# Convolution and states ahead of the Toeplitz products, and stores on GpSimd's queue

### What does this kernel compute?

```python
xn = layernorm(x)                                   # x: 16 x 2048 x 1024
x1, x2 = split(xn @ in_proj_w.T + in_proj_b, 2)     # 2048 channels each
u = silu(causal_conv4(x1, conv_w) + conv_b)         # 4 taps, each channel by itself
dt = exp(log_dt); dA = exp(dt * exp(A_log)); dB = dt * B     # 16 states a channel
h[t] = dA * h[t-1] + dB * u[t]; y[t] = sum_n(C * h[t])
s = (y * silu(x2)) @ out_proj_w.T + out_proj_b
hid = silu(xn @ w_gate.T / 127) * (xn @ w_up.T / 127)        # 3072 wide
out = x + s * silu(hid @ w_down.T / 127)
```

### Which lines change?

In each stage, the first convolution unit (in stage 7 the first states product) is issued before the Toeplitz product, which so far came first. The stores of x1 and of the gated tile move from SyncE's queue to GpSimd's, where they follow the loads of certain slabs. The early feed-forward slabs are taken as gate, up, gate, up rather than gate, gate, up, up.

```diff
-    early = [(what, 1, mh, p) for mh in range(NHX) for what in ("gate", "up") for p in range(2)]
+    early = [(what, 1, mh, p) for mh in range(NHX) for p in range(2) for what in ("gate", "up")]
...
+        def store_x1(e, i, h):
+            if h == 0:
+                e.wait_ge(zero_done, 2)
+                e.wait_ge(act_evac, taken["x1", i, NP - 1])
+            for k in range(4 * h, 4 * h + 4):
+                lo = XH * h + 512 * (k % 4) + 1
+                e.dma_start(out=x1_dr[i, :, k, :, :].rearrange("d g t -> g d t"),
+                            in_=x1_of(i)[:, lo:lo + XU]).then_inc(x1_out[2 * (i % 2) + h], 16)
+
+        def store_yt(e, i):
+            e.wait_ge(gate_done, i + 1)
+            e.dma_start(out=xg_dr[i], in_=yt[:]).then_inc(xg_out, 16)
...
         def sync_program(e):
...
                     load_e(i + 2)
-                    store_x1(i + 2, 0)
                 if i + 1 < NI:
                     load_x1r(i + 1, 7)
                 if i + 2 < NI:
-                    store_x1(i + 2, 1)
-                if i >= 1:
-                    e.wait_ge(gate_done, i)
-                    e.dma_start(out=xg_dr[i - 1], in_=yt[:]).then_inc(xg_out, 16)
-                if i + 2 < NI:
                     for k in range(NRP):
                         load_x1r(i + 2, k)
...
         def gpsimd_program(e):
...
+            x1_behind = {("x1", 3): 0, ("x2", 0): 1, ("up", 1, 0): NI - 2, ("x2", NI - 3): NI - 1}
+            x1_behind.update((("x2", i + 1), i + 2) for i in range(NI - 4))
+            yt_behind = {("up", 1, 0): NI - 5, ("gate", 1, 2): NI - 4, ("gate", 1, 4): NI - 3,
+                         ("up", 1, 5): NI - 2, ("up", 1, 8): NI - 1}
+            yt_behind.update((("x2", i + 1), i - 1) for i in range(1, NI - 4))
             for w in range(49, first + 4):
                 load_slab(w)
+                if slabs[w] in x1_behind:
+                    for h in range(2):
+                        store_x1(e, x1_behind[slabs[w]], h)
+                if slabs[w] in yt_behind:
+                    store_yt(e, yt_behind[slabs[w]])
...
         def tensor_program(e):
...
                 for st in range(8):
-                    if more or st < 7:
-                        toeplitz(*next_toep(i, st))
                     for k in range(2):
                         if more and k < len(units(st)):
                             conv(i + 1, units(st)[k])
+                        if more and st == 7:
+                            states(i + 1, k)
+                        if k == 0 and (more or st < 7):
+                            toeplitz(*next_toep(i, st))
                         if more and k == 1 and st < 7:
                             u_transpose(i + 1, units(st)[0])
                         if more and k == 1 and st in (5, 6):
                             w_transpose(i + 1, st - 5)
-                        if more and st == 7:
-                            states(i + 1, k)
                         if at[st, k][0] in ("x1", "x2"):
                             in_proj(at[st, k])
                         else:
```

More of the change, by code:

```diff
@@ L438, in sync_program @@
             load_e(1)
[L440 to L447, removed]
             def load_x1r(i, k):
@@ L457, in load_x1r @@
                                 in_=x1_dr[i, :, k].rearrange("d g t -> d (g t)")[:, tap:tap + 4 * XU - 3]).then_inc(x1r_in[n % NRP], 16)
-            store_x1(0, 0)
-            store_x1(0, 1)
             e.wait_ge(gemm_done, no["f2", 0, 7, 1] + 1)
@@ L463, in sync_program @@
                 load_x1r(0, k)
-            store_x1(1, 0)
-            store_x1(1, 1)
             for k in range(NRP, 8):
@@ L481, in sync_program @@
                 if i + 2 < NI:
-                    store_x1(i + 2, 1)
-                if i >= 1:
-                    e.wait_ge(gate_done, i)
-                    e.dma_start(out=xg_dr[i - 1], in_=yt[:]).then_inc(xg_out, 16)
-                if i + 2 < NI:
                     for k in range(NRP):
                         load_x1r(i + 2, k)
-            e.wait_ge(gate_done, NI)
-            e.dma_start(out=xg_dr[NI - 1], in_=yt[:]).then_inc(xg_out, 16)
             e.wait_ge(xg_out, 16 * NI)
```

### What does the profiler show before the change?

One profiled execution on the slowest core, in us unless ns is written; L12 is line 12 of the kernel. 1 busy time (PEld: TensorE's weight loads), 2 busy tenths in 40 slices (PEclk: granted clock), 3 DMA queues, 4 the chain that ended last, 5 costly groups with the idle time before them and its releaser, 6 DMA issues.

```text
span 1997.4 us, 40607 instructions; the slowest of 8 cores (1972.2 to 1997.4 us)
## 1 busy us (share of the span) xinstructions
PE 1934.6 (97%) x15360; PEld 898.7 (45%) x15360; DVE 910.1 (46%) x819; ACT 662.6 (33%) x1003; POOL 163.0 (8%) x292
## 2 busy tenths in 40 slices
PE   5999999999999999999899999999999999999998
PEld 2544444444444444444444444444444444444443
DVE  6852003777778787778773210122101221026565
ACT  3651224656665566555432211122111121100000
POOL 1113100000000000000002310122100110000000
PEclk9999999999999999999999999999999999999999
DMA  8989644666676666666726960477602454058993
GB/s 221 222 158 156 105 98 110 135 150 163 168 170 165 159 154 169 151 146 160 163 49 116 153 99 27 90 114 116 113 34 51 75 79 103 32 159 242 266 265 114
DMA packets 142393, 270.60 MB, mean 135 GB/s; under 512 B 20352, under 2 KB 75904, under 8 KB 140160
## 3 DMA queue, kind: packets, MB, share of 16 engines
q1 hardware_dynamic: 78656, 164.17, 31.1%
q0 software_dynamic: 47616, 75.52, 26.1%
q10 hardware_dynamic: 15936, 28.32, 4.1%
HBM read 281.46 MB, written 61.96 MB: 172 GB/s over the span
## 4 chain that ended last, share of the span: by engine, by line
PE 89%; DMA 4%; SPq 3%; issue 2%; DVE 1%; ACT 1%; DVEq 0%; ACTq 0%
PE ps_g L634 32%; PE ps_g L623 20%; PE ps_g L731 17%; PE ps_g L818 6%; PE ps_y L818 6%; PE ps_y L663 2%; DMA x1r<-x_dr 2%; DMA xin<-x 2%; PE ps_y L716 2%; PE ps_y L709 2%; PE ps_t L650 2%; SPq L456 1%; SPq L446 1%; PE ps_y L672 1%; PE ps_y L680 1%
## 5 line engine op out<-in xcount | busy, mean ns | idle before, releaser
L634 PE MATMUL ps_g<-xnt,wsl 128*128 128x512 bf16 x3072 | 677.5, 382 | 12.0 <-DVE x1h L1086 5.2
L623 PE MATMUL ps_g<-xnt,wsl 128*128 128x512 bf16 x2048 | 484.3, 381 | 6.2 <-issue 4.0
L634 PEld LDWEIGHTS ps_g<-xnt,wsl 128*128 128x128 bf16 x3072 | 300.4, 98 | 377.3 <-issue 28.2
L1086 DVE SCALAR_TENSOR_TENSOR hid<-ps_g,pack_sb,gat 128x512 bf16<-128x512 f32 x182 | 136.6, 751 | 612.8 <-PE ps_g L634 612.7
L1049 DVE TENSOR_TENSOR tsb<-ps_t,pbf_sb 128x2048 bf16<-128x2048 f32 x128 | 292.8, 2287 | 159.5 <-PE ps_t L650 158.0
L731 PE MATMUL ps_g<-wd,hid 128*128 128x512 bf16 x1456 | 318.7, 379 | 2.4 <-DVE hid L1086 2.4
L853 ACT ACTIVATE gat<-ps_g,pack_sb 128x512 bf16<-128x512 f32 x192 | 131.8, 689 | 470.5 <-PE ps_g L634 470.4
L623 PEld LDWEIGHTS ps_g<-xnt,wsl 128*128 128x128 bf16 x2048 | 185.7, 98 | 220.7 <-issue 33.1
L731 PEld LDWEIGHTS ps_g<-wd,hid 128*128 128x128 bf16 x1456 | 141.6, 98 | 174.6 <-issue 5.1
L908 ACT ACTIVATE gst<-ps_g,pack_sb 128x512 bf16<-128x512 f32 x64 | 44.1, 689 | 294.5 <-PE ps_g L731 294.5
L842 ACT ACTIVATE sx<-ps_g,pack_sb 128x512 bf16<-128x512 f32 x128 | 88.2, 689 | 150.2 <-PE ps_g L623 150.2
(11 more groups left out here) (68 smaller groups left out, 1184.3 us busy)
## 6 DMA issues: line engine op xcount, KB each, us to landing
x1r<-x_dr SPq DMA_DIRECT2D x512, 128.6 KB, 5.9
wsl<-wgr POOLq DMA_DIRECT2D x96, 256.0 KB, 4.0
wsl<-wur POOLq DMA_DIRECT2D x96, 256.0 KB, 4.3
x_dr<-x1h SPq DMA_DIRECT2D x128, 128.8 KB
xin<-x SPq DMA_DIRECT2D x32, 512.0 KB, 10.6
xg_dr<-yt SPq DMA_DIRECT2D x16, 1024.0 KB, 14.7
wd<-wdt POOLq DMA_DIRECT2D x48, 256.0 KB, 6.5
xnt<-xg_dr SPq DMA_DIRECT2D x12, 1024.0 KB, 10.4
```

The lines of the kernel that those rows point to most:

```text
L623: ins = e.matmul(ps[:, :], w[:, 128 * k:128 * (k + 1)], xnt[:, TOK * k + 512 * p:TOK * k + 512 * (p + 1)], start=(k == 0), stop=(k == NK - 1))
L634: ins = e.matmul(ps[:, :], w[:, 128 * k:128 * (k + 1)], xnt[:, lo:lo + 512], start=(k == 0), stop=(k == NK - 1))
L1086: e.scalar_tensor_tensor(hid_of(nb, mh)[:, 512 * p:512 * (p + 1)], ps_g[no[key] % 2][:, :], cns[:, 2:3], gat[:, lo:lo + 512], ALU.mult, AL ...
```

### What were the times without the change?

| | before |
|---|---|
| time, median of 3 runs | 1992.39 us (1991.88 to 2110.52) |
| profiled execution, time | 1998.95 us |
| its span, slowest core (5) | 1997.4 us, granted clock 0.994 |
| spans of all cores | 1972.2 to 1997.4 us |
| TensorE busy | 1934.6 us (97%) |
| VectorE busy | 910.1 us (46%) |
| ScalarE busy | 662.6 us (33%) |
| GpSimd busy | 163.0 us (8%) |
| chain that ended last | PE 89%, DMA 4%, SyncE's queue 3%, issue 2% |

### What was expected?

TensorE was taken to set the pace in the loop over the sixteen channel blocks. Gains of 6 us (order), 3 us (loads) and 4 us (slabs) summed to 13 us, giving 1979 us, range 1966 to 1993 us.

### Did it help?

The kernel now needs 0.53% more time.

The kernel became slower, by a little: 2001.36 us (median of 7 runs, from 1998.26 us on), a ratio to the kernel before of 1.0053 (95% interval 1.0037 to 1.0068), some 10 us where 13 us less were forecast.

A forecast was written before the change was run, and what follows sets the result against it.

The forecast's parts named there:

- GpSimd's queue has room, since it waits for matmuls most of the time: On GpSimd's queue, taking the moved stores: room claimed, with slabs asked for long ahead; no cost counted.
- TensorE's order: In the channel-block loop, convolution or states directly behind outputs: 13 us saved at most, 6 us kept after losses.
- A change of tile shape between groups: Between TensorE's groups of small matmuls: about 0.11 us each, one fewer per stage, eight stages in fifteen blocks.
- the loss at stage 4: At one stage's first convolution, waiting for ScalarE's copy of u: some 0.3 us a block lost instead of 0.11 saved.
- may lose its saving: At the stage behind the scans: the saving of one shape change, about 0.11 us, may be lost too.
- Loads of x1r: On SyncE's queue, freed of stores: loads come earlier, 3 us gained of the 4.3 us that convolution waited.
- Gate, up, gate, up: At early feed-forward slabs: VectorE empties one up bank a stage rather than two, gaining 4 of 5.2 us waited.
- The strongest way to a slower end: In all stages, later Toeplitz delays VectorE's evictions and convolution's waits hold up everything behind: 1.5 us a block lost, 2015 us.

### Why was the prediction wrong?

The forecast summed three gains: 6 us from fewer changes of tile shape on TensorE, 3 us from earlier loads once the stores left SyncE's queue, 4 us from taking the early feed-forward slabs as gate, up, gate, up. Measured was a loss of about 10 us (ratio 1.0053, 1.0037 to 1.0068).

**The main cause is the stores on GpSimd's queue.** The full change with only the stores put back took 1988.04 us (ratio 0.9983) against 2001.36 us with them moved: the move costs about 13 us here. With the stores alone moved, the kernel before took 1.0096 times as long. What they do is delay TensorE's own instructions. These arrive by DMA, in packets of 16 KB (131 packets, 2.15 MB a core in the profile), and with the stores moved TensorE stops more often, in the middle of groups of matmuls, until such a packet is there: 12.1 us per core in the loop over the channel blocks (330 to 1060 us) after the change, 4.6 us before, 4.4 us with the stores put back. Each of the 61 stops after the change came 1.25 to 2.96 us behind the landing of such a packet, and stops behind the same packet fell on the same matmul, on whichever core. The mean span of the eight cores differs by 9.9 us between the full change and the one with the stores put back. Of that, 7.7 us are stops (12.1 less 4.4), and about 2 us are clock: the mean granted clock is 0.9965 and 0.9975, and 0.001 of 1990 us is 2 us.

**The step that failed** was "GpSimd's queue has room, since it waits for matmuls most of the time". True of the queue, and beside the point: the stores share the DMA engines with the loads and with the instruction packets. On SyncE's queue, stores and loads were issued one after another. On two queues they run at the same time. The DMA rows of 540 to 900 us on the slowest core, after (packets, MB, share of 16 engines):

```profile
q1 hardware_dynamic: 13052, 34.41, 39.6%
q0 software_dynamic: 11696, 20.04, 31.2%
q8 instruction: 40, 0.66, 0.8%
```

Before the change, the same stretch had:

```profile
q1 hardware_dynamic: 23187, 52.28, 55.7%
q0 software_dynamic: 2304, 4.20, 8.2%
q8 instruction: 42, 0.69, 0.9%
```

Read the last columns together: a little less data (55 rather than 57 MB), but 72% rather than 65% of the engines' time, since the same stores take longer from GpSimd's queue; over the whole kernel, in the mean of eight cores, packets of x1 stores filled 64 us of 16 engines before and 94 us after, those of the gated tile 53 and 71 us. That share alone does not decide: it stayed at 72 and 71% in the two runs that follow. With the stores on GpSimd's queue and the loads held back until the stores had landed, the stops fell from 15.7 to 3.4 us per core (though the loads were then late, and the time stayed at 2009.05 us, against 2011.27 us with the stores alone moved). With the x1 stores cut to an eighth of their columns, and the loads as early as ever, stops fell to 5.9 us and the time to 1992.33 us (ratio 1.0007). So it is the x1 stores' data, moved beside the loads, that makes instruction packets late; whether by its bytes or by the number of its packets is not shown. How the DMA engines choose between the queues is not shown either.

The Trainium skill, "Runtime: NRT & Kernel Launch", section "Instruction fetch mechanics", says that instructions come in blocks of 16 KiB through a DMA queue of the sequencer's own, at a cost that is "mostly hidden". The trace agrees on the blocks, and on "mostly": of some 81 packets that a core took in the loop, 2.8 stopped TensorE before the change and 7.6 after. The rest is what the measurement adds: up to 3.7 us for one block, and 12.1 us per core. In "DMA: Bandwidth & Descriptors", section "SWDGE vs HWDGE vs iDMA", the Trainium skill says that the queues that GpSimd and SyncE feed are different ones inside each DMA engine, which takes them in turn. This would fit, and no run here shows it.

**TensorE's order: the mechanism was right, the losses too small.** A change of tile shape between groups was put at 0.11 us; 0.10 us was saved in each of stages 1, 2, 3, 5 and 6. But the first convolution of stage 4 waits for ScalarE's copy of u, that of stage 0 for VectorE's scans, and with Toeplitz behind them TensorE has nothing to put in the gap: 0.33 and 0.36 us more a block (5.49 to 5.82 us, 5.12 to 5.48 us). In stage 7 the saving came to nothing (5.54 to 5.57 us). Five times 0.10 less 0.33, 0.36 and 0.03 is a loss of 0.2 us a block, some 3 us in fifteen, where 6 us gained were counted; the order alone measured 1.0013 (0.9999 to 1.0026). With Toeplitz left first in stages 0, 4 and 7, the block fell from 43.26 to 42.74 us and the kernel took a ratio of 0.9972 (0.9958 to 0.9987). The forecast had the loss at stage 4 nearly to size and that at stage 0 only as "may lose its saving".

**Loads of x1r:** 3 us were counted, from 4.3 us that the slowest core waited for them before. But that was the longest such wait of all cores: from 540 to 1150 us four of the eight had none, and the mean was 1.15 us. After the change it was 0.73 us, and 1.73 us with the stores alone moved. So there was little to gain, and the term was put too high by some 2 to 3 us.

**Gate, up, gate, up:** 4 us were counted. The block with these slabs fell from 46.1 to 42.9 us, 3.2 us, about as forecast, and TensorE's wait for VectorE with them from 5.2 to 2.3 us.

**The sum:** some 23 us lie between the 13 us gained in the forecast and the 10 us lost. The order makes about 9 of them (3 lost where 6 were counted), the loads 2 to 3, the slabs 1, and the stops with their clock about 10. This split is an estimate from the figures above.

**The strongest way to a slower end** was put at late evictions of VectorE behind Toeplitz, 2015 us. That was not it: VectorE's waits for Toeplitz hardly changed in total (158 us before, 165 us after), and the order alone cost at most a few microseconds.

### What carries over to other kernels?

A long unrolled kernel such as this one has one more load on the DMA engines than its program shows: its instructions. Before a transfer is moved to a queue that "has room", look at what else the engines carry at that moment, and look for waits of the busiest engine that end in "issue" in the middle of a group of like instructions; here they were the sign that instructions came late. A reordering that saves a little at every stage should be made only at those stages where the work moved to the front has nothing to wait for. And a wait that is to be saved should be read on all cores: the 4.3 us of the slowest one were 1.15 us in the mean.

### What did the runs show of the hardware?

The stop of 3.63 us at 772 us was followed by matmuls at half the clock. Windows of the same core after the change (length, busy time of each engine, then granted clock, DMA share and GB/s):

```profile
772.00:775.50 3.50, 0.26 (x6) 0.00 (x0) 0.26 (x1) 0.74 (x2) 0.00 (x0) 1.00 0.93 223
776.00:779.00 3.00, 3.00 (x15) 0.87 (x14) 1.77 (x1) 0.69 (x1) 0.00 (x0) 0.50 0.97 204
780.00:783.00 3.00, 3.00 (x54) 1.61 (x51) 2.29 (x2) 2.69 (x4) 0.00 (x0) 1.00 0.85 237
```

The granted clock is 0.50 (1.2 GHz) from 776 to 779 us and 1.00 again from 780 us: the filler there steps on after 2.71 us (776.98 to 779.69 us) instead of 1.74 us, so this stop cost about a microsecond more in that filler alone than its own length.

The same store is cut differently by the two queues. From SyncE's queue the x1 stores went out in packets of 1030 bytes (16,384 of them on a core, 62 ns each in the mean of eight cores). From GpSimd's they went out in 4,096 packets of 4,120 bytes (322 ns) and 12,288 of 16 bytes (15 ns); the packets under 512 B on the page rose from 20,352 to 34,176. The cut alone does not make the stops: with the loads held back the packets were the same, and the stops few.
